# An attention and mixture-of-experts layer: ScalarE's expert program without its loop, one expert register per tile on TensorE, and a reordered start of the routing stage

### What does this kernel compute?

```python
# x: (2, 256, 56, 56); 6272 tokens of 256 channels
x = x + neighbourhood_attention(channel_norm(x))      # 7x7 window, 8 heads, then a 256x256 projection
t = to_tokens(x)
xf = layer_norm(t)                                    # (6272, 256)
gate_logits = xf @ Wg + bg                            # 8 experts
top_w, top_i = top_k(gate_logits, 2)
top_w = softmax(top_w)
for e in range(8):
    h = gelu(xf @ W1[e] + b1[e])                      # 256 -> 1024
    out = out + w_dense[:, e:e+1] * (h @ W2[e] + b2[e])   # 1024 -> 256
t = t + out
```

### What was edited?

In stage C the step sizes become 1, 2, eleven times 4, and 2 groups (14 steps in place of 13), with the pieces of the second-layer weights spread one to a step and two to each of the last two. The identity, the projection weights and the other constants are loaded from ScalarE's queue; the wait for the last constants is taken out of the path to the first projection. TensorE transposes the normalised rows before the next attention rows, and ScalarE copies them before it takes the attention rows. In stage E ScalarE's loop is written out, and TensorE reads the expert of a tile once and keeps the register for both layers.

```diff
-STEPS_C = (TOKENS // 128 + GPS - 1) // GPS
-LAST_G = TOKENS // 128 - GPS * (STEPS_C - 1)
+SIZES = [1, 2] + 11 * [GPS] + [2]
+STEPS_C = len(SIZES)
...
-        parts = [list(range(2 * i, 2 * i + 2)) if i < 3 else [i + 3] for i in range(STEPS_C)]
+        parts = [[i] if i < STEPS_C - 2 else [2 * i - 12, 2 * i - 11] for i in range(STEPS_C)]
...
                 load_a(0)
-                for dst, src in ((id_c[:, :], ident), (w_p[:, :, :], wproj), (w_g[:, :, :], wg)):
-                    sp.dma_start(dst, src).then_inc(w_ld, 16)
-                sp.dma_start(b_f[:, :], bproj.to_broadcast([128, C])).then_inc(b_ld, 16)
                 load_x(0)
                 load_a(1)
                 load_x(1)
-                sp.dma_start(b_g[:, :], bg.to_broadcast([128, E])).then_inc(k_in, 16)
-                sp.dma_start(cf[:, :], consts).then_inc(k_in, 16)
-                sp.dma_start(tok_sb[:, :], tok_no).then_inc(k_in, 16)
-                sp.dma_start(tri_sb[:, :, :], tri).then_inc(k_in, 16)
-                sp.dma_start(tc[:, :], tiles).then_inc(k_in, 16)
+                sp.dma_start(w_g[:, :, :], wg).then_inc(g_ld, 16)
...
-                pe.wait_ge(w_ld, 48)
+                pe.wait_ge(w_ld, 32)
                 turn_attention(0)
                 pe.wait_ge(ready, 1)
                 project(0)
                 turn_attention(1)
-                pe.wait_ge(k_in, 80)
+                pe.wait_ge(g_ld, 16)
                 for i in range(STEPS_C):
                     if i + 1 < STEPS_C:
                         project(i + 1)
+                    turn_xn(i)
                     if i + 2 < STEPS_C:
                         turn_attention(i + 2)
-                    turn_xn(i)
+                    if i == 1:
+                        pe.wait_ge(k_in, 80)
                     if i:
                         rank(i - 1)
                     gate_logits(i)
...
             def _(act):
+                act.dma_start(id_c[:, :], ident).then_inc(w_ld, 16)
+                act.dma_start(w_p[:, :, :], wproj).then_inc(w_ld, 16)
+                act.dma_start(b_f[:, :], bproj.to_broadcast([128, C])).then_inc(b_ld, 16)
+                act.dma_start(b_g[:, :], bg.to_broadcast([128, E])).then_inc(k_in, 16)
+                act.dma_start(cf[:, :], consts).then_inc(k_in, 16)
+                act.dma_start(tri_sb[:, :, :], tri).then_inc(k_in, 16)
+                act.dma_start(tok_sb[:, :], tok_no).then_inc(k_in, 16)
+                act.dma_start(tc[:, :], tiles).then_inc(k_in, 16)
                 act.wait_ge(ready, 1)
...
                 for i in range(STEPS_C):
                     roots(i)
-                    high_w2(parts[i][0])
                     normalise(i)
+                    for p in parts[i]:
+                        high_w2(p)
+                    take_xn(i)
                     if i + 2 < STEPS_C:
                         take_attention(i + 2)
                     high_half(i)
-                    take_xn(i)
-                    for p in parts[i][1:]:
-                        high_w2(p)
...
-                    dve.wait_ge(k_in, 80)
-                    dve.tensor_copy(carry[:, :], base).then_inc(ready, 1)
+                    last.then_inc(ready, 1)
...
                 def choose(i):
+                    if i == 0:
+                        dve.wait_ge(k_in, 80)
+                        link(dve.tensor_copy(carry[:, :], base))
...
                 with pe.Fori(0, NT // U - 1) as i:
+                    e = expert(U * i)
                     for j in range(U):
-                        up(j + 1, expert(U * i + j + 1), False)
+                        after = expert(U * i + j + 1)
+                        up(j + 1, after, False)
                         turn(j + 2)
-                        down(j, expert(U * i + j))
+                        down(j, e)
+                        e = after
...
-                with act.Fori(0, NT // 2) as i:
-                    for j in range(2):
-                        e = act.value_load(tile_expert[0:1, bass.ds(2 * i + j, 1)], min_val=0, max_val=E - 1)
-                        for hc in range(HC):
-                            act.wait_ge(h_ok, j * HC + hc + 1)
-                            act.activation(gf[:, hc % 4, :], ps_h[:, hc % 4, 0:ST], ACT.Gelu,
-                                           bias=b1_sb[:, bass.ds(e * HC + hc, 1)], scale=1.0 / WSCALE).then_inc(g_ok, 1)
-                    act.sem_inc(h_ok, -2 * HC)
+                for n in range(NT):
+                    e = act.value_load(tile_expert[0:1, n:n + 1], min_val=0, max_val=E - 1)
+                    for hc in range(HC):
+                        act.wait_ge(h_ok, n * HC + hc + 1)
+                        act.activation(gf[:, hc % 4, :], ps_h[:, hc % 4, 0:ST], ACT.Gelu,
+                                       bias=b1_sb[:, bass.ds(e * HC + hc, 1)], scale=1.0 / WSCALE).then_inc(g_ok, 1)
```

More of the change, by code:

```diff
@@ L855, in stage_c @@
         tri_sb = sb("c_tri", [128, 2, 128], BF16)
-        tok_sb = sb("c_tok", [128, STEPS_C * GPS], I32)
+        tok_sb = sb("c_tok", [128, TOKENS // 128], I32)
         a_sb = sb("c_a", [128, 2, GPS, C], F32)
@@ L903, in stage_c @@
         b_ld = sem("c_b_ld")
+        g_ld = sem("c_g_ld")
         k_in = sem("c_k_in")
@@ L936, in groups, with begin @@
         def groups(i):
-            return GPS if i < STEPS_C - 1 else LAST_G
+            return SIZES[i]
+        def begin(i):
+            return sum(SIZES[:i])
         def rows(t, i):
-            n = groups(i)
-            return t[i * GPS * 128:(i * GPS + n) * 128, :].rearrange("(g p) c -> p g c", p=128)
+            return t[begin(i) * 128:begin(i + 1) * 128, :].rearrange("(g p) c -> p g c", p=128)
         def sent_before(i):
@@ L1167, in bias_rows @@
                 def bias_rows():
-                    dve.wait_ge(b_ld, 16)
                     dve.memset(b_rows[96:128, :], 0.0)
@@ L1173, in bias_rows @@
                     dve.memset(hot[:, :, :, :].rearrange("p s b e -> p (s b e)").bitcast(F32), 0.0)
+                    dve.wait_ge(b_ld, 16)
                     for n in range(3):
                         link(dve.tensor_copy(b_part[:, :], b_f[:, :]))
-                        dve.tensor_copy(b_rows[32 * n:32 * n + 32, :], b_part[32 * n:32 * n + 32, :])
+                        last = dve.tensor_copy(b_rows[32 * n:32 * n + 32, :], b_part[32 * n:32 * n + 32, :])
                         if n < 2:
                             link(dve.tensor_tensor(b_f[:, :], b_f[:, :], b_part[:, :], ALU.subtract))
-                    dve.wait_ge(k_in, 80)
-                    dve.tensor_copy(carry[:, :], base).then_inc(ready, 1)
+                    last.then_inc(ready, 1)
                 def residual(i):
@@ L1192, in residual @@
                     else:
-                        dve.tensor_tensor(x1[:, s, 0, :], ps_p[:, 0, 0:C], x_sb[:, s, 0, :], ALU.add).then_inc(add_ok, 1)
+                        dve.tensor_tensor(x1[:, s, 0:n, :].rearrange("p g c -> p (g c)"), ps_p[:, 0, 0:n * C],
+                                          x_sb[:, s, 0:n, :].rearrange("p g c -> p (g c)"), ALU.add).then_inc(add_ok, 1)
                     dve.wait_ge(add_ok, i + 1)
@@ L1236, in place @@
                                       carry[:, :].rearrange("p (a e) -> p a e", a=1).to_broadcast([128, n, E]), ALU.add)
-                    link(dve.tensor_copy(xs[:, r, 0:n // 2, TAIL], tok_sb[:, i * GPS:i * GPS + n // 2]))
+                    link(dve.tensor_copy(xs[:, r, 0:n // 2, TAIL], tok_sb[:, begin(i):begin(i + 1)]))
                     dve.tensor_tensor(carry[:, :], ps_r[:, n * E:(n + 1) * E], carry[:, :], ALU.add).then_inc(pos_ok, 1)
@@ L1305, in tables @@
     spare[:, TAIL] = TOKENS + np.arange(ST)
-    tok_no = 128 * np.arange(STEPS_C * GPS)[None] + p
+    tok_no = 128 * np.arange(TOKENS // 128)[None] + p
     return (np.concatenate(route, 1).astype(np.float32), np.concatenate(tiles)[None].astype(np.float32), tri,
@@ L1489, in _ @@
                 with pe.Fori(0, NT // U - 1) as i:
+                    e = expert(U * i)
                     for j in range(U):
-                        up(j + 1, expert(U * i + j + 1), False)
+                        after = expert(U * i + j + 1)
+                        up(j + 1, after, False)
                         turn(j + 2)
-                        down(j, expert(U * i + j))
+                        down(j, e)
+                        e = after
+                e = expert(NT - U)
                 for j in range(U):
-                    n = NT - U + j
                     if j + 1 < U:
-                        up(j + 1, expert(n + 1), False)
+                        after = expert(NT - U + j + 1)
+                        up(j + 1, after, False)
                     else:
@@ L1501, in _ @@
                         turn(j + 2)
-                    down(j, expert(n))
+                    down(j, e)
+                    e = after
             @block.scalar
             def _(act):
-                with act.Fori(0, NT // 2) as i:
```

(9 more changed lines are left out.)

### What does the profiler show before the change?

The page is one execution under the profiler, slowest core; times in us unless marked ns, Lnnn a source line. Parts: engine busy times, 40 slices in busy tenths (PEclk is TensorE's granted clock), DMA queues, the critical chain, the costliest instruction groups (busy, mean ns, idle before and its releaser), DMA issues. The chain is left out here.

```text
span 1418.9 us, 38575 instructions
## 1 busy us (share of the span) xinstructions
PE 1168.9 (82%) x12144; PEld 982.0 (69%) x12145; DVE 892.0 (63%) x3140; ACT 654.8 (46%) x1329; POOL 729.9 (51%) x792
## 2 busy tenths in 40 slices
PE   2888828898888947888179999999999999999995
PEld 1656528788887836777157777777777777777774
DVE  6766628888888835766345555565555555565652
ACT  2555528888888825455033333333333333333331
POOL 5111126666666601766625555555555555555555
PEclk9999968999999978777589999999999999999998
DMA  7666668767767547987512222222222222222222
GB/s 164 195 195 203 181 173 187 191 183 186 182 182 192 151 132 238 305 292 231 166 32 47 40 45 46 46 46 46 42 45 43 46 39 45 46 46 46 46 43 27
DMA packets 152179, 169.79 MB, mean 120 GB/s; under 512 B 14287, under 2 KB 143967, under 8 KB 151719
## 3 DMA queue, kind: packets, MB, share of 16 engines
q1 hardware_dynamic: 115958, 132.10, 33.5%
q0 software_dynamic: 21920, 29.38, 12.5%
q10 hardware_dynamic: 14240, 7.55, 2.1%
HBM read 108.36 MB, written 65.49 MB: 123 GB/s over the span
## 5 line engine op out<-in xcount | busy, mean ns | idle before, releaser
L1462 PE MATMUL e_ps_h<-e_xt,w1s 128*128 128x256 f16 x2688 | 321.1, 275 | 29.3 <-DVE e_g_lo L1535 25.1
L1511 ACT ACTIVATE e_gf<-e_ps_h,keep_b 128x256 f32<-128x256 f32 x448 | 203.6, 475 | 266.8 <-PE e_ps_h L1462 266.4
L1477 PE MATMUL e_ps_y<-w2s,e_g_hi 128*128 x1792 | 297.8, 273 | 18.4 <-issue 18.3
L1462 PEld LDWEIGHTS e_ps_h<-e_xt,w1s 128*128 x2688 | 246.3, 98 | 95.2 <-issue 55.9
L1477 PE MATMUL e_ps_y<-w2s,e_g_lo 128*128 x896 | 244.2, 273 | 0.0
L825 POOL TENSOR_TENSOR b_p<-b_s,b_p 128x392 f16<-128x392 f32 x196 | 182.8, 932 | 118.3 <-DVE b_p L723 114.4
L1415 POOL DMA_INDIRECT out<-e_y,e_xg x112 | 181.0, 1616 | 78.4 <-POOLq L1412 44.5
L1535 DVE TENSOR_TENSOR e_g_lo<-e_gf,e_g_hi 128x256 f16<-128x256 f32 x448 | 201.0, 449 | 15.5
L1477 PEld LDWEIGHTS e_ps_y<-w2s,e_g_hi 128*128 128x128 f16 x1792 | 175.0, 98 | 49.7 <-issue 27.8
L1533 DVE CAST e_g_hi<-e_gf 128x256 f16<-128x256 f32 x448 | 138.7, 310 | 53.9 <-ACT e_gf L1511 53.9
L780 ACT ACTIVATE b_s<-b_s,b_neg_max 128x196 f32<-128x196 f32 x392 | 158.4, 455 | 19.7 <-DVE b_neg_max L704 19.3
(11 more groups left out here) (143 smaller groups left out, 1719.7 us busy)
## 6 DMA issues: line engine op xcount, KB each, us to landing
b_v<-v_rows SPq DMA_DIRECT2D x196, 99.5 KB
e_xg<-slots SPq DMA_DIRECT2D x56, 273.0 KB, 2.8
b_k<-qk_hi SPq DMA_DIRECT2D x56, 196.0 KB
a_w_in<-in_w SPq DMA_DIRECT2D x16, 512.0 KB, 3.9
c_w_in<-in_w SPq DMA_DIRECT2D x16, 512.0 KB, 6.3
v_rows<-a_v SPq DMA_DIRECT2D x14, 455.0 KB, 6.7
a_x<-in_x SPq DMA_DIRECT2D x14, 448.0 KB, 6.6
qk_hi<-a_o_hi SPq DMA_DIRECT2D x14, 448.0 KB, 4.6
```

What stands on the lines that cost most here:

```text
L1462: mm = pe.matmul(ps_h[:, hc % 4, 0:ST], w1s[:, bass.ds(e, 1), w, a:a + 128].rearrange("p a n -> p (a n)"), xt[:, s, :, 2 * p + k, :], star ...
L1477: mm = pe.matmul(ps_y[:, s, h * C:(h + 1) * C], g[:, s, hc, h * 128:(h + 1) * 128], w2s[:, bass.ds(e, 1), w, a:a + C].rearrange("p a n -> ...
L1511: act.activation(gf[:, hc % 4, :], ps_h[:, hc % 4, 0:ST], ACT.Gelu, bias=b1_sb[:, bass.ds(e * HC + hc, 1)], scale=1.0 / WSCALE).then_inc(g ...
```

### What were the times without the change?

| what | us |
|---|---|
| median of three runs | 1417.42 |
| profiled execution | 1420.68 |
| its span | 1418.9 |
| TensorE busy | 1168.9 (82%) |
| VectorE busy | 892.0 (63%) |
| ScalarE busy | 654.8 (46%) |
| GpSimd busy | 729.9 (51%) |
| routing: first load issued | 508.46 |
| routing: first projection starts | 522.70 |
| routing: first and last residual add of a four-group step | 529.5, 665.9 |
| routing: GpSimd's first and last scatter start | 560.5, 704.8 |
| experts: first transpose | 713.95 |

### What was predicted before the run?

TensorE was taken to limit the expert stage and GpSimd's 98 scatters to end routing; 24 + 12 = 36 us expert plus 16 us routing, 52 us off 1417.4, gave 1365 us, range 1350 to 1386.

### Did it help?

The kernel now needs 4.9% less time.

The changed kernel takes 1350.38 us, the median of four runs (1346.84 to 1352.15), against 1419.45 us for the kernel before in its runs with it (1414.5 to 1423.82). The ratio is 0.951, with a 95% interval of 0.949 to 0.954: 69 us less. The span of the profiled execution fell from 1418.9 to 1350.3 us.

What follows compares the result with a forecast made beforehand.

Steps and rivals of the forecast that it cites:

- all idle time of TensorE: Upper case for the expert stage: TensorE's 44 us idle over 56 tiles all taken, giving 1350 us.
- The table load: Expert stage, ScalarE's loop: unrolled, it loads its table once, 27 of 28 waits of TensorE vanish, 24 us less.
- The forecast's way to a slower kernel: Expert stage: 448 unrolled activations wait for code 1 us a tile, routing gives nothing, 1437 us; chance of slower 0.02.
- The expert's register: Expert stage: keeping the register instead of TensorE's second read takes most of 18.3 us before second-layer matmuls, 12 us less.
- The routing stage: Routing: earlier first scatters and slightly faster steps let the last scatters end near 690 instead of 706, 16 us earlier.
- the steps go only about 1 us faster: Routing steps, 12.4 us apart: moving normalised rows first removes about 1.7 us, about 1 kept with DMA 91% busy.
- The forecast's floor of 1.27 us each: End of routing: GpSimd's 98 scatters, 1.27 us apart, take 125 us at least.
- its first scatter (537 us): Routing: with a one-tile first step and no wait for the last constant, scatters start at 537 instead of 560.5.

### Why was the prediction right, and where its sizes were off?

The forecast was 1365 us with a range of 1350 to 1386. The measured 1350.4 us lies 0.4 us inside its lower edge. The direction and the two mechanisms of the expert stage held; two terms of the expert stage and the reasoning on the routing stage did not have the right size. That the time still fell inside the range is partly luck: the forecast said that all idle time of TensorE, if taken, would give 1350, but its 44 us in the expert stage and its 16 us in routing, taken off 1417.4, give 1357.

**The main cause.** The gain is mostly the expert stage, where TensorE is the limit and stood still at two places: behind ScalarE's late activations once in each pair of tiles, and before the second layer of each tile. From first transpose to end the stage went from 704.9 to 655.7 us, 49 of the 69 us. With the expert stage put back to that of before, the kernel took 1399.9 us instead of 1350.4, and each of the two waits was taken away alone, for 28.2 and 26.7 us.

**The table load, right, 24 us forecast and 28 measured.** The forecast said that ScalarE's loop loads its table in each of 28 passes, that the activations therefore start late, and that TensorE then waits about 0.9 us for a PSUM buffer. Written out alone, ScalarE's program took 28.2 us off the kernel. That it is the load and its place, not the loop, was shown by keeping the loop and running one dummy GELU of one column ahead of the wait: 26.6 us less with all 28 loads still executed. The forecast's way to a slower kernel, in which the written-out program waits for its code, did not show. A load of 1.28 us costs about 1 us when it stands behind ScalarE's wait for its matmuls, and nothing in the 6 us of idle time ahead of that wait. The gain is larger than the 24 us forecast although TensorE's wait for the low halves shrank by about that much: with the load out of the way, the idle time before the second-layer matmuls also fell, from 18.3 to 11.6 us. The Trainium skill's page "ScalarE: Activation LUTs" (What ACT_TABLE_LOAD costs) gives about 1283 ns for a load, and the trace agrees (1283 ns on average over 28). The same page of the Trainium skill adds about 1380 ns of drain for every switch to a different set. Here each pass loads for the same function, GELU, and the activation starts 0.02 us after the load (in the kernel before one load starts at 1008.65 us and takes 1.28, and its activation starts at 1009.95), so no such second part stood between the two.

**The expert's register, right in kind, 12 us forecast and 27 measured.** The forecast took 18.3 us of idle time before the second-layer matmuls as the bound and two thirds of it as the gain. Both choices were wrong. With TensorE's two reads a tile kept, but both moved ahead of the 48 first-layer matmuls, the kernel took 26.7 us less. The read cost about 0.5 us a tile where only eight short transposes stood ahead of it in TensorE's queue, and nothing measurable behind the 48 second-layer matmuls of the tile before. And the printed idle time understates a gap, because it counts from the end that the profile gives the last matmul, while in an unbroken stream the next one starts 0.16 us before that end; over 54 gaps this is 9 us more. For the same reason the 44 us taken as all of TensorE's idle time was no ceiling: the stage gave 49. The Trainium skill's page "TensorE: Matmul & The Clock Gate" (Step-by-step: what each phase is for) says that the drain of one matmul overlaps the fill of the next, so that one matmul alone takes longer than its share of a stream; the trace agrees, with second-layer matmuls that are given 273 ns each in a stretch where matmuls start 109 ns apart on average (200 us by 1839).

The two expert terms overlap. By matmul counts each change alone gives 28.6 and 26.3 us, and both together 49, some 6 us less than the sum. The traces show where: once the table load is off the path, only 11.6 us of printed idle time are left before the second layer, and the 54 gaps hide 8.6 us more. By this estimate the register can then add 20.2 us and not 27, and 28.6 + 20.2 is the 49 measured. Why those gaps become shorter is not shown.

**The routing stage, 16 us forecast, 17 measured on the kernel (12 to 21) and 16 to 23 in the stage, partly by errors that cancel.** The forecast let the steps go only about 1 us faster, because the DMA engines were 91% busy. They were not at a limit: from 550 to 600 us they moved 359 GB/s in the changed kernel where they had moved 283, and the steps went from 12.4 to 9.0 us apart. What was missed is TensorE's clock. In the kernel before, TensorE waited 1.7 us on average before the gate matmuls of a step (20.5 us in 12 waits). The lines around one such wait:
```profile
606.21 3.31 PE L1064 MATMUL c_ps_g<-c_w_g,c_xt 128*128 128x8 f32 x16 [1.87 <-ACT c_xt L1118]
...
611.46 1.91 PE L1036 MATMUL c_ps_p<-c_w_p,c_at 128*128 128x256 f32 x4
...
613.38 1.03 PE L1036 MATMUL c_ps_p<-c_w_p,c_at 128*128 128x256 f32 x4
```
The granted clock is 1.00 (2.4 GHz) from 601 to 606 us, falls during the gate matmuls that follow the wait, is 0.50 (1.2 GHz) from 607 to 613 us, and is 1.00 again from 614 to 620 us. Four projection matmuls take 1.91 us at the lower level and 1.03 us at the upper one. In the changed kernel the granted clock stays at 1.00 from 558 to 590 us, more than three steps, and TensorE's longest wait there is 0.7 us; later it still dips, to a mean of 0.72 from 590 to 596 us. Nine full steps in the kernel before, in the changed kernel, and in the changed kernel with the old order within a step (TensorE's transposes, ScalarE's copies and the weight piece together) add this up:
```profile
541.36:652.91 111.55, 91.98 (x511) 77.37 (x512) 72.05 (x294) 53.21 (x80) 66.70 (x62) 0.76 0.88 278
```
```profile
545.06:626.95 81.89, 75.47 (x546) 64.20 (x545) 70.82 (x299) 55.81 (x83) 58.99 (x53) 0.96 1.05 358
```
```profile
543.12:655.34 112.22, 95.29 (x547) 81.26 (x546) 70.84 (x298) 53.73 (x81) 67.24 (x65) 0.77 0.84 271
```
Against the old order, the changed one spends 19.8 us less of busy TensorE time on the same matmuls (95.29 to 75.47, at a granted clock of 0.77 and 0.96) and 10.5 us less standing still (16.93 to 6.42). That is 2.2 and 1.2 us a step, so the clock was worth more than the wait itself. With the old order put back, the kernel took 1363.8 us, 13.4 more. That the clock follows the order is measured; that it is the wait within the order that brings it down is argued from the lines above, and which of the three moved pieces removes the wait was not run by itself.

The second miss takes that gain partly back: once slots come fast enough, GpSimd's scatters set the end. From 558 to 686 us the changed kernel sends the last 92 of them with only 0.3 us between, 1.39 us from start to start, and ScalarE waits 17.5 us for their buffers. The forecast's floor of 1.27 us each was a little low, and its first scatter (537 us) was a little early: 541.5, in a run whose stage began 3.7 us late. The small first steps bring little, 3.9 us by the times and 3.1 by the traces, both within the spread, since the 12 us of earlier start are mostly waited away between the small steps.

**What is left open.** The order gives about 15 us (189.4 us of stage with it undone, against 174.1) and the sizes about 3 (177.2). The stage with everything undone took 190.5 to 197.3 us in four traces, so what remains for the constants on ScalarE's queue, the later wait for them and the interplay of the three is anything from nothing to 5 us; it was not run by itself. That the one trace of before shows 23 us more in the stage, where the times of the kernel give 17, needs no further cause: that trace has the longest routing stage of the four.

### What carries over to other kernels?

Look at where an overhead instruction stands, not only at its length: a table load or a register read costs time behind the wait or the short burst that the bottleneck engine hangs on, and next to nothing ahead of it. Price a gap of TensorE by the start-to-start distance with and without it, not by the printed idle time. When a step's TensorE work runs at a low granted clock, look for the wait ahead of it: here a reordering that took 1.2 us of waiting out of a step made the step 3.4 us shorter. After removing it ask which engine, here GpSimd's scatters, sets the pace next.

### What did the runs show of the hardware that I had not expected?

A busy share of 0.90 of the DMA engines was no ceiling: from 550 to 600 us it went with 283 GB/s before, and the same kind of transfers ran at a share of 1.06 and 359 GB/s once the program asked for them faster. Two orders of the same TensorE work differ by 88 ns in the mean projection matmul (511 against 423), at a granted clock of 0.77 and 0.96 over nine steps, and the one with the lower clock had 22.7 us of waiting before its gate matmuls where the other had 2.8. And 448 activations written out, with their waits and register reads, let TensorE run as fast as the loop with its table load moved ahead of the wait: 1781 matmuls in 200 us with either.
